# Second attention's quantise stage: first residual in PSUM by TensorE, v rounded by ScalarE

## What was changed

TensorE gets a part in the stage. Into two PSUM banks a batch it multiplies the quantised float32 values by the identity and adds the first bf16 part multiplied by a matrix with -1 on its diagonal (less6), so PSUM holds the remainder; ScalarE's second copy and VectorE's subtraction read it there. GpSimd sets up less6 and does nothing else. VectorE no longer rounds v: ScalarE does, into int16, and then copies to bf16 as before.

```diff
@@ -1174,70 +1174,92 @@
         ways = lambda name: [sem(f"{name}{x}") for x in range(WAYS)]
         qi = sb("qi", [P, WAYS, 4, S], I16)
         parts = sb("parts6", [P, WAYS, 3, 4, S], BF16)
-        vi = sb("vi", [P, WAYS, 2, D], I16)
-        qi_ready, qb_ready, hi_out, mid_in, mid_out, low_out, stored, vi_ready, nv_out = (
-            ways(n) for n in ("qi_ready", "qb_ready", "hi_out6", "mid_in6", "mid_out6", "low_out6", "stored6",
-                              "vi_ready", "nv_out"))
-        at_work = sem("at_work6")
+        vi = sb("vi", [P, 2, 2, D], I16)
+        less = sb("less6", [P, P], BF16)
+        pr = ctx.enter_context(nc.psum_tensor("pr6", [P, WAYS, 4, S], F32))
+        qi_ready, v_ready, hi_out, rest_done, mid_out, low_out, stored = (
+            ways(n) for n in ("qi_ready", "v_ready", "hi_out6", "rest_done", "mid_out6", "low_out6", "stored6"))
+        less_set, vi_ready = sem("less_set"), sem("vi_ready")
         block = ctx.enter_context(nc.Block())
         by_op = lambda t: t.rearrange("p (a m) t -> p a m t", a=2)
         row = lambda t: t[:, :, :].unsqueeze(2).broadcast_to([P, 2, 2, S])
         batch = lambda way, turn: turn * WAYS + way
         values = lambda way, turn: c.qk32[:, :, ds(batch(way, turn) * S, S)]
 
+        @block.gpsimd
+        def _(pool):
+            pool.memset(less[:, :], 0.0).then_inc(less_set, 1)
+            pool.wait_ge(less_set, 1)
+            pool.affine_select(out=less[:, :], in_=less[:, :], compare_op=ALU.not_equal, fill=-1.0, base=0,
+                               channel_multiplier=1, pattern=[[-1, P]]).then_inc(less_set, 1)
         @block.vector
         def _(dve):
             def quantise(way, turn):
-                dve.wait_ge(qb_ready[way], turn + 1)
                 dve.tensor_tensor(by_op(qi[:, way]), by_op(values(way, turn)), row(c.qi_row), ALU.mult)\
                     .then_inc(qi_ready[way], 1)
-                dve.wait_ge(nv_out[way], turn + 1)
-                dve.tensor_scalar(vi[:, way], c.v32[:, ds(batch(way, turn) * 2, 2), :], c.vinv[:, :], None, ALU.mult)\
-                    .then_inc(vi_ready[way], 1)
                 dve.wait_ge(qi_ready[way], turn + 1)
                 dve.tensor_tensor(by_op(values(way, turn)), by_op(qi[:, way]), row(c.qs_row), ALU.mult)\
-                    .then_inc(qb_ready[way], 1)
+                    .then_inc(v_ready[way], 1)
 
             def split(way, turn):
                 dve.wait_ge(mid_out[way], turn + 1)
-                dve.tensor_tensor(parts[:, way, 2], values(way, turn), parts[:, way, 1], ALU.subtract)\
+                dve.tensor_tensor(parts[:, way, 2], pr[:, way], parts[:, way, 1], ALU.subtract)\
                     .then_inc(low_out[way], 1)
 
             ahead(dve, quantise, split, NB // WAYS, WAYS)
-        @block.gpsimd
-        def _(pool):
-            with pool.Fori(0, NB // WAYS) as turn:
-                for way in range(WAYS):
-                    pool.wait_ge(hi_out[way], turn + 1)
-                    pool.tensor_tensor(values(way, turn), values(way, turn), parts[:, way, 0], ALU.subtract)\
-                        .then_inc(mid_in[way], 1)
 
         @block.scalar
         def _(act):
-            start_at(act, 1, nv_out, qb_ready)
             start_at(act, 16, stored)
+            def first(way, turn):
+                act.wait_ge(v_ready[way], turn + 1)
+                act.wait_ge(stored[way], turn * 16 + 16)
+                act.activation(parts[:, way, 0], values(way, turn), ACT.Copy).then_inc(hi_out[way], 1)
+            def round_v(way, turn):
+                two = ds(batch(way, turn) * 2, 2)
+                act.activation(vi[:, way % 2], c.v32[:, two, :], ACT.Copy, scale=c.vinv[:, :]).then_inc(vi_ready, 1)
+                act.wait_ge(vi_ready, batch(way, turn) + 1)
+                act.activation(c.nv[:, two, :], vi[:, way % 2], ACT.Copy)
+            def second(way, turn):
+                act.wait_ge(rest_done[way], turn + 1)
+                act.activation(parts[:, way, 1], pr[:, way], ACT.Copy).then_inc(mid_out[way], 1)
             with act.Fori(0, NB // WAYS) as turn:
                 for way in range(WAYS):
-                    act.wait_ge(qb_ready[way], turn + 2)
-                    act.wait_ge(stored[way], turn * 16 + 16)
-                    act.sem_inc(at_work, 1)
-                    act.activation(parts[:, way, 0], values(way, turn), ACT.Copy).then_inc(hi_out[way], 1)
-                    act.wait_ge(vi_ready[way], turn + 1)
-                    act.activation(c.nv[:, ds(batch(way, turn) * 2, 2), :], vi[:, way], ACT.Copy)\
-                        .then_inc(nv_out[way], 1)
+                    first(way, turn)
+                    round_v(way, turn)
                 for way in range(WAYS):
-                    act.wait_ge(mid_in[way], turn + 1)
-                    act.sem_inc(at_work, 1)
-                    act.activation(parts[:, way, 1], values(way, turn), ACT.Copy).then_inc(mid_out[way], 1)
+                    second(way, turn)
+        @block.tensor
+        def _(pe):
+            start_at(pe, 1, low_out)
+            pe.wait_ge(less_set, 2)
+            with pe.Fori(0, NB // WAYS) as turn:
+                for way in range(WAYS):
+                    pe.wait_ge(v_ready[way], turn + 1)
+                    pe.wait_ge(low_out[way], turn + 1)
+                    for m in range(0, 4, 2):
+                        pe.matmul(pr[:, way, m:m + 2, :], c.ident[:, :],
+                                  c.qk32[:, m:m + 2, ds(batch(way, turn) * S, S)], start=True, stop=False)
+                    pe.wait_ge(hi_out[way], turn + 1)
+                    for m in range(0, 4, 2):
+                        ins = pe.matmul(pr[:, way, m:m + 2, :], less[:, :], parts[:, way, 0, m:m + 2, :], start=False,
+                                        stop=True)
+                    ins.then_inc(rest_done[way], 1)
 
         @block.sync
         def _(sp):
             with sp.Fori(0, NB // WAYS) as turn:
                 for way in range(WAYS):
-                    sp.wait_ge(low_out[way], turn + 1)
+                    sp.wait_ge(low_out[way], turn + 2)
                     sp.dma_start(c.qk_dram[ds(batch(way, turn), 1)].rearrange("b q (m p) t -> p (b q m) t", p=P),
                                  parts[:, way].rearrange("p q m t -> p (q m) t")).then_inc(stored[way], 16)
             for way in range(WAYS):

```

## The computation

```python
def _quant_seq_blocks(x, tile):            # q and k: one scale for each block of 32 positions
    xr = x.reshape(B, H, S // tile, tile, D)
    mx = jnp.max(jnp.abs(xr), axis=(0, 1, 3, 4), keepdims=True)
    scale = mx / QMAX
    q = jnp.clip(jnp.round(xr / scale), -QMAX, QMAX) * scale
...
qb = _quant_seq_blocks(q, TILE)
kb = _quant_seq_blocks(k, TILE)
scores = jnp.einsum('bhqd,bhkd->bhqk', qb, kb) * d ** (-0.5)
probs = _pla_softmax(scores)
ctx = jnp.einsum('bhqk,bhkd->bhqd', probs, _quant(v))      # v: one scale for all
```

## Where the time went without the edit

| what | value |
|---|---|
| median of 3 runs | 2089.94 us (2087.57 to 2092.09) |
| the profiled execution, its own time | 2096.77 us |
| its span in the trace | 2095.1 us |
| mean granted TensorE clock | 0.814 |

### One profiled run, no edit

How to read it: one execution, slowest core, us unless ns; L and a number is a source line. 1 busy time by engine, 2 the same in 40 slices (tenths; PEclk the granted TensorE clock), 3 DMA queues, 4 the chain that set the end, 5 groups by cost and what they waited for, 6 DMA issues and landing times. The chain is left out here.

```text
span 2095.1 us, 33815 instructions
## 1 busy us (share of the span) xinstructions
PE 1389.4 (66%) x9354; PEld 867.0 (41%) x9355; DVE 1364.4 (65%) x2079; ACT 1021.4 (49%) x1444; POOL 640.6 (31%) x857
## 2 busy tenths in 40 slices
PE   0785888886735101889988888355554634999990
PEld 0673555554314100333333333022222523999990
DVE  6654556553778994899999998468887664222223
ACT  0342444443807332888888888356663211333330
POOL 6001344444100232556566565300004024000005
PEclk9997999997957555999999999755555556999995
DMA  8243222220000046455555554689991501111105
GB/s 235 63 124 113 81 85 87 87 84 5 0 0 0 0 131 155 163 186 192 194 187 192 192 192 167 263 280 319 316 313 50 180 33 65 36 38 35 38 28 166
DMA packets 245793, 265.81 MB, mean 127 GB/s; under 512 B 30993, under 2 KB 205842, under 8 KB 245746
## 3 DMA queue, kind: packets, MB, share of 16 engines
q1 hardware_dynamic: 230002, 238.54, 34.5%
q0 software_dynamic: 6480, 17.70, 2.7%
q10 hardware_dynamic: 9264, 9.04, 1.3%
HBM read 152.72 MB, written 111.80 MB: 126 GB/s over the span
## 5 line engine op out<-in xcount | busy, mean ns | idle before, releaser
L1437 POOL TENSOR_SCALAR stair<-group 128x1024 f16<-128x1024 int16 x256 | 267.4, 1045 | 164.1 <-ACT group L1456 153.4
L1516 DVE TENSOR_REDUCE nmax<-pA 128x2 f32<-128x512 f32 x244 | 167.7, 687 | 46.7 <-PE pA L1564 46.7
L1806 ACT ACTIVATE pb<-pi 128x1024 bf16<-128x1024 int16 x128 | 135.2, 1057 | 114.2 <-DVE pi L1780 111.4
L1780 DVE TENSOR_TENSOR pi<-ex,pr 128x1024 int16<-128x1024 f32 x128 | 154.7, 1219 | 49.0 <-DMA ex<-ex_dram 24.7
L1564 PE MATMUL pA<-k_st,q_st 96*128 96x256 bf16 x488 | 96.3, 279 | 129.7 <-DVE k_st L1511 129.2
L550 POOL TENSOR_SCALAR_AFFINE_SELECT prob<-prob 128x512 f32<-128x512 f32 x192 | 115.7, 634 | 191.9 <-ACT prob L710 191.9
L1583 PE MATMUL pT<-stair,eye 128*128 128x512 f16 x512 | 133.0, 382 | 48.0 <-POOL stair L1437 48.0
L1522 DVE SCALAR_TENSOR_TENSOR pT<-fixed,pT 128x1024 f32<-128x1024 int32 x128 | 156.4, 1222 | 8.6 <-PE pT L1590 8.6
L1461 ACT ACTIVATE power<-pT,cols 128x1024 f32<-128x1024 f32 x128 | 141.9, 1109 | 41.1 <-PE pT L1583 39.8
L1530 DVE SCALAR_TENSOR_TENSOR ex<-pT,power 128x1024 f32<-128x1024 f32 x128 | 155.3, 1214 | 0.3
L1456 ACT ACTIVATE group<-fixed,cols 128x1024 int16<-128x1024 int32 x128 | 146.9, 1148 | 4.8
(11 more groups left out here) (326 smaller groups left out, 2934.6 us busy)
## 6 DMA issues: line engine op xcount, KB each, us to landing
ex_dram<-ex SPq DMA_DIRECT2D x128, 512.0 KB, 3.0
ex<-ex_dram SPq DMA_DIRECT2D x128, 512.0 KB, 4.7
qk_dram<-parts SPq DMA_DIRECT2D x32, 768.0 KB, 4.2
q_st<-qk_dram SPq DMA_DIRECT2D x384, 64.0 KB, 2.5
k_st<-qk_dram SPq DMA_DIRECT2D x384, 64.0 KB, 2.4
ew<-in_L_ffn_W ACTq DMA_DIRECT2D x8, 1024.0 KB, 18.6
ew<-in_L_ffn_W SPq DMA_DIRECT2D x8, 1024.0 KB, 8.8
sorted_x<-zero SPq DMA_DIRECT2D x39, 128.0 KB
```

The lines of the kernel that those rows point to most:

```text
L1437: ins = pool.tensor_scalar(stair[:, k, x, :], group[:, k, :], 250 / 3, off, ALU.mult, ALU.add)
L1516: dve.tensor_reduce(nmax[:, :, h], slot.rearrange("p (j k) -> p j k", j=2), AX.X, ALU.max, negate=True).then_inc(maxed, 1)
L1780: dve.tensor_tensor(pi[:, g % 2], ex[:, g % RING], pr[g % 2][:, :].unsqueeze(1).broadcast_to([P, 2, 512]), ALU.mult)\
L1806: act.activation(pb[:, g % 2], pi[:, g % 2], ACT.Copy).then_inc(cast, 1)
```

## Forecast, written ahead of the run

VectorE, stretched by GpSimd, was taken to bound the quantise stage before, the store and ScalarE after; an earlier first split and 17.8 us turns end it about 23 us earlier: 2089.9 - 23 = 2067 us, range 2059 to 2076.

## Measured

The kernel now needs 0.85% less time.

| | before | after |
|---|---|---|
| median | 2091.02 us (2087.57 to 2092.87, 4 runs) | 2072.81 us (2069.25 to 2076.87, 4 runs) |
| the profiled execution, its own time | 2096.77 us | 2069.25 us |
| its span | 2095.1 us | 2067.5 us |
| mean granted TensorE clock | 0.814 | 0.832 |

The ratio after to before is 0.9915, 95% interval 0.9891 to 0.9939: 18 us faster.

What follows compares the result with a forecast made beforehand.

Steps and rivals of the forecast that it cites:

- Main cause: Quantise stage: GpSimd's subtraction stretches VectorE's multiplications from 1.21 to up to 3.14 us; taking GpSimd out removes this.
- The length of the stage: Quantise stage: splits start at 721.7, 739.5, 757.3 and 775.1; last ends near 780 instead of 803.2, about 23 us earlier.
- the first split 18.2 us behind the start: Quantise stage: VectorE needs some 2.3 us a batch, so eight batches put the first split at 721.7 instead of 732.4.
- turns of 17.8 us: Quantise stage: 5.9 us to the next rounding, three more 2.75 us apart, about 2.5 with v, 1.1 for the second rounding.
- landing stores and ScalarE set the turn: Quantise stage after the first split: the store and ScalarE, not VectorE, set the turn, 17.8 us.
- TensorE hidden: Quantise stage: TensorE's new work, 4.3 us a batch at clock 0.50, 17.2 us a turn, just hidden behind 17.8 us.
- The 0.9 us: Quantise stage: estimate for a batch's two bf16 TensorE passes at clock 0.50, beside 3.4 us for four float32 passes.
- 1 us had been allowed: End of the quantise stage: a cold TensorE costs perhaps 1 us.
- the stages before and behind keep their times: Stages around the quantise stage: no change in their times, so the kernel takes 2089.9 - 23 = 2067 us.
- The prediction's way to be slower: Quantise stage: low-clock products without overlap, 6.5 us a batch, stage some 9 us later, 2099 us; chance of slower 0.05.

## Review

### Why the prediction held, but for one step

**Main cause, as forecast.** The kernel became faster because GpSimd no longer works beside VectorE. In the quantise stage VectorE set the turn, with one wait of 1.9 us in 24.6, and in the first three of its four turns each 2.1 to 3.1 us subtraction of GpSimd stretched one instruction of VectorE: six multiplications of q and k from 1.2 to 3.1 us, and six roundings of v from 0.5 to between 2.0 and 2.3 us. After, no multiplication is over 1.23 us, and the stage takes 86.3 us instead of 110.1. With GpSimd's subtraction put back beside the new path, its result unused, the stage took 102.1 us and the kernel 2082.4 us against 2072.8. With v alone moved to ScalarE and GpSimd left as it was, the stage took the same 102.1 us; with GpSimd alone out and v left on VectorE it took 87.6. So GpSimd's absence brings 16 us of stage time on top of the move of v, the move of v 8 us by itself and only 1.3 us once GpSimd is out. Both kernels with GpSimd's subtraction and without v on VectorE take 102.1 us, with the remainder from GpSimd in the one and from TensorE in the other: the new path through PSUM earned nothing while VectorE was held up. The Trainium skill, "SBUF — State Buffer", section "Who interferes with whom", says that a VectorE instruction with two SBUF inputs contends with a GpSimd instruction that reads SBUF; the trace agrees: the multiplications have two SBUF inputs, and 1.2 us became 3.1. The roundings of v have one tensor and one value a partition as inputs, and the trace shows them stretched as well, so two tensors are not what all the stretched instructions have in common.

**The length of the stage: right.** A split is VectorE's subtraction that gives the third part, a turn the time from one group of four splits to the next. The prediction had the first split 18.2 us behind the start, measured 19.2, because without v's rounding between them the second multiplication waits for the result of the first (2.40 us a batch, 2.3 was said); turns of 17.8 us, measured 17.5, 17.4 and 17.4; in all 23 us saved, measured 23.8. As it said, landing stores and ScalarE set the turn after: 5.8 us from the split to ScalarE's next first copy, and VectorE idle 3.2 us ahead of its second and third group of splits. ScalarE's first copies follow each other by 2.7 to 2.8 us, of which it stands 0.3 to 0.4 us for a store to land.

**TensorE hidden: right, its clock better than assumed.** It was costed at the lower clock throughout, 3.4 us for the four float32 passes. They took 3.4 to 3.8 us only at the head of a turn, behind 3 to 7 us of idle or none of TensorE's work at all; the others took 1.9 to 2.2 us, at a granted clock of 1.00 (2.4 GHz) in the stretch from 725 to 733.6 us. The 0.9 us that the prediction gave the two bf16 products at that clock had no row behind it; where the trace has both of a batch, most pairs took 0.6 us. Nothing waited for TensorE at either clock, at the end of the stage neither, where 1 us had been allowed.

**The step that failed: "the stages before and behind keep their times".** The stage of the exponentials behind the changed one took 520.1 us instead of 513.2, with the same work. The prediction put the effect on the neighbouring stages at nothing. But GpSimd pays about 7.5 us, once, ahead of its first TENSOR_TENSOR behind a PARTITION_ALL_REDUCE. Before, that was the subtraction in the quantise stage, which began 7.3 us after its input was there; the profile of before showed it as 14.8 us of "issue" idle on GpSimd, and the prediction read past it. With GpSimd out of the stage, the next TENSOR_TENSOR is the small subtraction of the maxima at the head of the exponentials, with a row of waiting engines behind it: 7.7 us of idle at 799.7 us, right behind two MODIFY_POOL_CONFIG on GpSimd's queue that this place did not have before. With one 128x128 subtraction added to GpSimd's start of the quantise stage the wait and the two MODIFY_POOL_CONFIG moved there (7.76 us, beside other work), the exponentials took 512.5 us and the kernel 2066.1 us instead of 2072.8. That is where a 24 us gain became 18. The single times of the two kernels overlap, so it is the gap and the stage in the traces, more than the medians, that show this. The prediction's 2067 us is thus near the time of the kernel with that one instruction added, and 6 us short for the one measured. That the measured median lies within its range of 2059 to 2076 us is in part luck: nothing in the prediction allowed for this cost. The Trainium skill, "GPSIMD Engine Reference", section "2.1 Instruction dispatch", tells of about 6 us at the first call of a freshly loaded kernel, with no visible instruction in the profile; the trace agrees in kind, with starts 6.7 to 7.9 us late in the six traces. That it is code that is loaded, no run here shows; which instruction pays, and that it is paid once, they do. That the PARTITION_ALL_REDUCE is what makes it due again is read from where the waits stand, and no run leaves one out.

**The prediction's way to be slower** (TensorE's products at the low clock, one after the other with the roundings, 6.5 us a batch) did not come: with the clock up, the products of one batch follow those of the one before by 2.1 us (708.15 to 710.29 us), beside other work. Whether it would have come with the clock at 0.50, no run shows.

### What to carry to other kernels

Taking GpSimd out of a stage that VectorE bounds frees VectorE of more than its own work: in this kernel that was one stretched instruction for each GpSimd instruction, seen in the maxima and not the medians of VectorE's rows. When an engine's first instruction of a kind leaves a stage, ask what it paid there, and who pays it next: here an "issue" idle of 7 to 8 us on GpSimd behind a PARTITION_ALL_REDUCE moved to the next TENSOR_TENSOR, and a small dummy one in slack time took it off the path.

Two savings on one bounding engine do not add: 8 us by the one and 22.5 us by the other made 23.8, since behind VectorE the stores and ScalarE were waiting to set the turn.

### What the runs showed of the hardware

- GpSimd's first TENSOR_TENSOR behind a PARTITION_ALL_REDUCE came behind 7.70, 7.76 and 7.87 us of idle in or behind the quantise stage, in three traces without GpSimd's large subtraction there, and began 7.1 to 7.3 us after its input in the three with it. At the addition to h behind the last all-reduce the idle was 6.68 to 7.82 us in six traces. MEMSET, affine select and CAST in between had no such wait and did not take it on them.
- VectorE and GpSimd slow each other: beside GpSimd's subtractions VectorE's multiplications of 128x1024 took 3.0 to 3.15 us instead of 1.21; GpSimd's subtraction of 128x1024 took 2.12 us at its shortest, and 3.09 us as the median where VectorE's two-input multiplications ran back to back.
